# Routing inside an attention loop: new slot layout, fewer VectorE operations, router one step earlier

## What was changed

- `slots` is laid out rank by rank: slot = rank * 8 + expert instead of expert * 512 + rank; the expert phase reads rows with a stride of 8. The ranks' products carry the factor 8 in their constants and add the expert's number by one more product, so that a rank past the capacity lands past the end of `slots` without an operation of its own.
- The router's bias is added by a TensorE product; `max` and `max_index` read PSUM. The gate is stored as exp(top2 - top1) by ScalarE straight into the row, and 1/(1 + e) is taken in the expert phase. The token's number is written by GpSimd.
- Router products and rowT move from lag 5 to lag 4, routing stands ahead of x1_of, ranks and slot numbers from lag 6 to lag 5; the loop has 20 steps instead of 21. Half of the last batch's row is normalized by VectorE.

The diff, cut to its core:

```diff
-        STEPS = UNITS + 5
+        STEPS = UNITS + 4
...
-                rows = slots[e * CAP:(e + 1) * CAP, :].rearrange("(t p) r -> p t r", p=P)
+                rows = slots.rearrange("(t p e) r -> e p t r", p=P, e=E)[e]
...
-                    link(nc.gpsimd.tensor_tensor(rs_1[:, :], rs_1[:, :], eps_half[:, 0:2], ALU.pow))
-                    for i in range(2):
+                    nc.gpsimd.tensor_tensor(rs_1[:, :], rs_1[:, :], eps_half[:, 0:2], ALU.pow).then_inc(rs_1_ready, 1)
+                    pool.wait_ge(rs_1_ready, b + 1)
+                    for i in range(1 if b == NBATCH - 1 else 0, 2):
                         last = nc.gpsimd.tensor_scalar(nb_1[:, i:i + 1], mv_1[:, i, 0:1], rs_1[:, i:i + 1], -1.0, ALU.mult, ALU.mult)
                     last.then_inc(x1_rstd, 1)
-                if step == UNITS + 1:
-                    scatter(5, [1])
-                if (b := batch_at(step, 6)) is not None:
-                    scatter(b, [0])
+                if (b := batch_at(step, 5)) is not None:
+                    scatter(b, [0] if step == UNITS - 1 else range(2))
+                if (b := batch_at(step, 4)) is not None:
+                    pool.wait_ge(row_ready, b + 1)
+                    nc.gpsimd.iota(row[:, b % ROWS, :, TOKEN].bitcast(U32), pattern=[[P, 2]], base=2 * b * P,
+                                   channel_multiplier=1).then_inc(token_set, 1)
                 if (b := batch_at(step, 2)) is not None:
                     pool.wait_ge(h_stats, b + 1)
                     link(nc.gpsimd.tensor_scalar(rs_h[:, :], mv_h[:, :, 1], LN_EPS, None, ALU.add))
                     nc.gpsimd.tensor_tensor(rs_h[:, :], rs_h[:, :], eps_half[:, 0:2], ALU.pow).then_inc(h_rstd, 1)
-                if (b := batch_at(step, 6)) is not None and b != 5:
-                    scatter(b, [1])
+                if step == UNITS:
+                    scatter(5, [1])
...
-                act.wait_ge(picked, b + 1)
-                nc.scalar.activation(gexp[:, b % 2, :], gdiff[:, b % 2, :], ACT.Exp).then_inc(gexp_ready, 1)
+
+                act.wait_ge(topped, b + 1)
+                for i in range(2):
+                    last = nc.scalar.activation(row[:, b % ROWS, i, GATE:GATE + 1], top[:, i, 0:1], ACT.Exp,
+                                                bias=top[:, i, 1:2], scale=-1.0)
+                last.then_inc(gexp_ready, 1)
...
-                if (b := batch_at(step, 5)) is not None:
-                    act.wait_ge(row_turned, b + 1)
-                    if b >= 1:
-                        act.wait_ge(router_done, b)
-                    nc.scalar.activation(rowT[:, :, :], ps_r.rearrange("p (k s) -> p k s", k=KC), ACT.Copy).then_inc(rowT_ready, 1)
                 if 0 <= step - 1 < UNITS:
                     act.wait_ge(oT_done, step)
                     if step >= 2:
...
                     act.wait_ge(x1_rstd, b + 1)
                     if b >= ROWS:
                         act.wait_ge(rows_out[(b - ROWS) % 2], 64 * ((b - ROWS) // 2 + 1))
-                    for i in range(2):
+                    for i in range(1 if b == NBATCH - 1 else 0, 2):
                         last = nc.scalar.activation(row[:, b % ROWS, i, 0:D], x_all[:, 2 * b + i, :], ACT.Identity,
                                                     bias=nb_1[:, i:i + 1], scale=rs_1[:, i:i + 1])
                     last.then_inc(row_ready, 1)
                 if 2 <= step + 1 < UNITS:
                     diag_queries(step + 1)
-                if (b := batch_at(step, 6)) is not None and b <= 5:
-                    pair_exp(b)
                 if step + 1 < UNITS:
                     decay_exp(step + 1)
+                if (b := batch_at(step, 5)) is not None:
+                    pair_exp(b)
+                if (b := batch_at(step, 4)) is not None:
+                    act.wait_ge(row_turned, b + 1)
+                    if b >= 1:
+                        act.wait_ge(router_done, b)
+                    nc.scalar.activation(rowT[:, :, :], ps_r.rearrange("p (k s) -> p k s", k=KC), ACT.Copy).then_inc(rowT_ready, 1)
...
+            def routing(b):
+                dve.wait_ge(router_done, b + 1)
+                if b >= 1:
+                    dve.wait_ge(gexp_ready, b)
+                for i in range(2):
+                    last = nc.vector.max(top[:, i, :], ps_r[:, i * E:(i + 1) * E])
+                last.then_inc(topped, 1)
+                dve.wait_ge(topped, b + 1)
+                for i in range(2):
+                    last = nc.vector.max_index(topi[:, i, :], top[:, i, :], ps_r[:, i * E:(i + 1) * E])
+                link(last)
+                pair = row[:, b % ROWS, :, FIRST:FIRST + 2]
+                link(nc.vector.tensor_copy(pair, topi[:, :, 0:2]))
+                nc.vector.tensor_tensor(hot[:, :, :, :], iota_e[:, :].unsqueeze(1).unsqueeze(1).broadcast_to([P, 2, 2, E]),
+                                        pair.unsqueeze(3).broadcast_to([P, 2, 2, E]), ALU.is_equal).then_inc(picked, 1)
+                dve.wait_ge(picked, b + 1)
+                link(nc.vector.tensor_reduce(chosen[:, :], hot[:, :, :, :].rearrange("p i k e -> p e (i k)"), AX_X, ALU.add))
+                nc.vector.tensor_tensor(before[:, b + 1, :], before[:, b, :], chosen[:, :], ALU.add).then_inc(counted, 1)
+
+            def last_row_half():
+
+                b = NBATCH - 1
+                dve.wait_ge(rs_1_ready, b + 1)
+                dve.wait_ge(rows_out[(b - ROWS) % 2], 64 * ((b - ROWS) // 2 + 1))
+                nc.vector.tensor_scalar(row[:, b % ROWS, 0, 0:D], x_all[:, 2 * b, :], mv_1[:, 0, 0:1], rs_1[:, 0:1],
+                                        ALU.subtract, ALU.mult).then_inc(half_ready, 1)
+
             def slots_of(b):
                 dve.wait_ge(ranked, b + 1)
-                nc.vector.tensor_tensor(hotrank[:, :, :, :], hot[:, b % 2, :, :, :],
+                nc.vector.tensor_tensor(hotslot[:, :, :, :], hot[:, :, :, :],
                                         ps_r[:, 64:64 + 2 * E].rearrange("p (i e) -> p i e", i=2).unsqueeze(2)
                                         .broadcast_to([P, 2, 2, E]), ALU.mult).then_inc(hot_ranked, 1)
                 dve.wait_ge(hot_ranked, b + 1)
-                link(nc.vector.tensor_reduce(rank[:, :, :], hotrank[:, :, :, :], AX_X, ALU.add))
-                nc.vector.tensor_scalar(over[:, :, :], rank[:, :, :], float(CAP), DROPPED, ALU.is_ge, ALU.mult)
-                link(nc.vector.scalar_tensor_tensor(out=slot_f[:, :, :], in0=topf[:, b % 2, :, :], scalar=float(CAP),
-                                                    in1=rank[:, :, :], op0=ALU.mult, op1=ALU.add))
                 if b >= 2:
                     dve.wait_ge(rows_out[b % 2], 64 * (b // 2))
-                nc.vector.tensor_tensor(slot_i[:, b % 2, :].rearrange("p (i k) -> p i k", i=2), slot_f[:, :, :],
-                                        over[:, :, :], ALU.add)
-                dve.wait_ge(gexp_ready, b + 1)
-                rw = row[:, b % ROWS, :, :]
-                link(nc.vector.tensor_scalar(gdiff[:, b % 2, :], gexp[:, b % 2, :], 1.0, None, ALU.add))
-                link(nc.vector.reciprocal(rw[:, :, GATE], gdiff[:, b % 2, :]))
-                nc.vector.tensor_tensor(rw[:, :, GATE + 1], gexp[:, b % 2, :], rw[:, :, GATE], ALU.mult)
-                nc.vector.tensor_copy(rw[:, :, FIRST], topf[:, b % 2, :, 0])
-                nc.vector.tensor_copy(rw[:, :, TOKEN].bitcast(U32), token_id[:, 2 * b:2 * b + 2]).then_inc(placed, 1)
-
-            def routing(b):
-                dve.wait_ge(router_done, b + 1)
-                if b >= 2:
-                    dve.wait_ge(gexp_ready, b - 1)
-                    dve.wait_ge(placed, b - 1)
-                link(nc.vector.tensor_tensor(logits[:, :, :], ps_r[:, 0:2 * E].rearrange("p (i e) -> p i e", i=2),
-                                             br_b[:, :].unsqueeze(1).broadcast_to([P, 2, E]), ALU.add))
-                for i in range(2):
-                    last = nc.vector.max(top[:, i, :], logits[:, i, :])
-                link(last)
-                for i in range(2):
-                    last = nc.vector.max_index(topi[:, i, :], top[:, i, :], logits[:, i, :])
-                nc.vector.tensor_tensor(gdiff[:, b % 2, :], top[:, :, 1], top[:, :, 0], ALU.subtract)
-                link(last)
-                link(nc.vector.tensor_copy(topf[:, b % 2, :, :], topi[:, :, 0:2]))
-                link(nc.vector.tensor_tensor(hot[:, b % 2, :, :, :],
-                                             iota_e[:, :].unsqueeze(1).unsqueeze(1).broadcast_to([P, 2, 2, E]),
-                                             topf[:, b % 2, :, :].unsqueeze(3).broadcast_to([P, 2, 2, E]), ALU.is_equal))
-                if b >= 1:
-                    dve.wait_ge(ranked, b)
-                link(nc.vector.tensor_tensor(sel[:, :, :], hot[:, b % 2, :, 0, :], hot[:, b % 2, :, 1, :], ALU.add))
```

(106 more changed lines are left out.)

## The computation

```python
x = x + _L0_xattn_ref(_layernorm(x), ctx, ctx, ...)     # gated attention: C = qk * D_mat, h = C/(norm) @ v, layernorm
x = x + _L0_ffn_ref(_layernorm(x), Wr, br, W1, b1, W2, b2)
# inside _L0_ffn_ref, N = 2048, E = 8, K = 2, cap = 512:
logits = xf @ Wr + br
topv, topi = jax.lax.top_k(logits, K)
gates = jax.nn.softmax(topv, axis=-1)
sel = jax.nn.one_hot(topi, E, dtype=jnp.int32).sum(1)
rank = jnp.cumsum(sel, axis=0) - sel
keep = (sel > 0) & (rank < cap)
...                                                     # buf: token of each (expert, rank)
h = gelu(xg @ W1 + b1); out = h @ W2 + b2               # per expert, on its 512 slots
final = zeros.at[buf].add(out * gate)
```

## The kernel as it stood

| what | value |
|---|---|
| median of 3 runs | 375.26 us (373.89 to 375.37) |
| the profiled execution: time, span | 373.96 us, 372.2 us |
| busy over the span: TensorE, VectorE, ScalarE, GpSimd | 302.1, 237.4, 195.6, 202.8 us |
| 104.5 to 116.5 us (in the loop): TensorE, VectorE, ScalarE, GpSimd busy of 12.00 us | 9.99, 10.84, 7.30, 7.29 us |
| 155 to 170 us (tail of the loop): the same, of 15.00 us | 2.79, 2.23, 2.11, 6.07 us |
| granted TensorE clock at 60 to 141, 141 to 155, 155 to 170, 170 to 372 us | 1.00, 0.52, 0.50, 0.96 |
| VectorE, routing of a batch (L745 to L762) | 125.16 to 126.96 us |
| VectorE, slot numbers and gates of a batch (L720 to L738) | 128.44 to 129.93 us |
| the last slot numbers and gates ready | 157.62 us |

### One profiled run, no edit

One profiled execution on the slowest core, in us unless ns is written; L12 is line 12 of the kernel. 1 busy time (PEld: TensorE's weight loads), 2 busy tenths in 40 slices (PEclk: granted clock), 3 DMA queues, 4 the chain that ended last, 5 costly groups with the idle time before them and its releaser, 6 DMA issues.

```text
span 372.2 us, 6391 instructions
## 1 busy us (share of the span) xinstructions
PE 302.1 (81%) x2161; PEld 255.8 (69%) x2161; DVE 237.4 (64%) x633; ACT 195.6 (53%) x373; POOL 202.8 (54%) x272
## 2 busy tenths in 40 slices
PE   0696589898978762308999999999999999999970
PEld 0564357676666641306999998999989999998960
DVE  6751757999888998403665676765667656675320
ACT  1346556674676530303666665666656566665500
POOL 3460621337655574652833584855948559485670
PEclk9999569999999996555999999999999999999995
DMA  6940292002202212726535543455534542000110
GB/s 194 352 157 2 72 341 69 30 30 86 87 30 69 76 66 80 232 71 236 169 87 178 163 150 123 141 168 170 154 123 143 157 160 75 21 23 14 50 56 14
DMA packets 34248, 43.00 MB, mean 116 GB/s; under 512 B 4354, under 2 KB 27600, under 8 KB 34088
## 3 DMA queue, kind: packets, MB, share of 16 engines
q1 hardware_dynamic: 28648, 32.84, 27.9%
q0 software_dynamic: 4608, 9.53, 7.5%
q10 hardware_dynamic: 960, 0.23, 0.4%
HBM read 30.71 MB, written 14.81 MB: 122 GB/s over the span
## 4 chain that ended last, share of the span: by engine, by line
PE 60%; DVE 15%; issue 6%; POOL 6%; DMA 5%; ACT 3%; SPq 1%; POOLq 0%; DVEq 0%; ACTq 0%
PE ps_s L1116 25%; PE ps_a L1133 11%; PE ps_f L1133 5%; PE ps_o L1133 5%; DMA x_all<-in_x_dram 3%; POOL slots L420 3%; DVE cmat L831 3%; PE ps_x L1095 2%; PE ps_a L1147 2%; DVE x_all L811 1%; PE ps_f L944 1%; PE ps_o L1020 1%; PE ps_s L956 1%; DVE stat L795 1%; ACT row L574 1%
## 5 line engine op out<-in xcount | busy, mean ns | idle before, releaser
L888 DVE TENSOR_TENSOR w_lo<-w_raw,w_hi 128x512 fp32r<-128x512 f32 x56 | 44.7, 798 | 57.3 <-ACT w_hi L622 57.2
L616 ACT ACTIVATE g_f<-ps_s,b_cols 128x512 f32<-128x512 f32 x64 | 44.1, 688 | 63.5 <-PE ps_s L1116 63.2
L895 DVE TENSOR_TENSOR g_lo<-g_f,g_hi 128x512 fp32r<-128x512 f32 x64 | 50.8, 794 | 5.1 <-ACT g_hi L626 5.1
L1116 PE MATMUL ps_s<-x_hi,w_hi 128*128 128x512 f32 x128 | 52.1, 407 | 0.7 <-DVE x_lo L852 0.7
L481 POOL DMA_INDIRECT out_dram<-res,token x32 | 33.7, 1052 | 33.2 <-DVE res L879 26.4
L1116 PE MATMUL ps_s<-x_hi,w_lo 128*128 128x512 f32 x128 | 51.3, 401 | 0.0
L1116 PE MATMUL ps_s<-x_lo,w_hi 128*128 128x512 f32 x128 | 51.3, 400 | 0.0
L471 POOL DMA_INDIRECT acc<-out_dram,token x32 | 34.0, 1063 | 27.3 <-DMA out_dram<-res,token 19.0
L420 POOL DMA_INDIRECT slots<-row,slot_i x32 | 32.5, 1017 | 29.8 <-DVE row L738 22.9
L626 ACT ACTIVATE g_hi<-g_f 128x512 fp32r<-128x512 f32 x64 | 39.8, 622 | 0.3
L622 ACT ACTIVATE w_hi<-w_raw 128x512 fp32r<-128x512 f32 x56 | 34.8, 622 | 0.0
(11 more groups left out here) (214 smaller groups left out, 741.0 us busy)
## 6 DMA issues: line engine op xcount, KB each, us to landing
w_raw<-in_L_ffn_W_dram SPq DMA_DIRECT2D x64, 256.0 KB, 2.9
slots<-pad_row SPq DMA_DIRECT2D x1, 4160.0 KB, 15.6
xg<-slots SPq DMA_DIRECT2D x7, 520.0 KB, 3.9
x_all<-in_x_dram SPq DMA_DIRECT2D x4, 512.0 KB, 9.4
c_all<-in_ctx_dram SPq DMA_DIRECT2D x4, 512.0 KB, 9.9
out_dram<-x_all SPq DMA_DIRECT2D x8, 256.0 KB, 2.2
b_b<-in_L_ffn_b_dram SPq DMA_DIRECT2D x1, 1024.0 KB, 6.4
xg<-slots SPq DMA_DIRECT2D x4, 130.0 KB, 2.2
```

Of the source, the lines that this page charges most:

```text
L616: nc.scalar.activation(g_f[:, g % 3, :], ps_s[:, (g % 2) * CAP:(g % 2 + 1) * CAP], ACT.Gelu, bias=b1_cols[:, g:g + 1]).then_inc(gelu_done, 1)
L888: nc.vector.tensor_tensor(w_lo[(e + 1) % 2][:, j, :], w_raw[:, j, :], w_hi[(e + 1) % 2][:, j, :].bitcast(F32), ALU.subtract).then_inc(w_lo ...
L895: nc.vector.tensor_tensor(g_lo[:, g % HJ, :], g_f[:, g % 3, :], g_hi[:, g % HJ, :].bitcast(F32), ALU.subtract).then_inc(g_lo_ready, 1)
L1116: last = mm(bank, a, b[:, s, k, :], start=(n == 0), stop=(n == 3 * KC - 1))
```

## Forecast, written ahead of the run

The prediction took a longer ring through TensorE's wait for rowT to bound the attention loop: 375.3 + 7.2 (five rounds) + 2.7 (step 3 to 5) - 1.8 (tail) = 383.4 us, predicted as 383, range 374 to 388.

## On the chip

Run time went up by 8.4%.

The changed kernel took 405.98 us (median of 4 runs, 405.31 to 406.7) beside 374.7 us for the kernel before (4 runs): a ratio of 1.0836, 95% interval 1.0801 to 1.0871. It is slower by about 31 us. The spans of the two profiled executions are 403.7 and 372.2 us.

The account below looks back on a forecast made before the run.

Parts of the forecast that it names:

- a ring from one odd cmat to the next: Attention loop: router's products wait for rowT ahead of attend and scores, so odd cmats follow each other in 13.2 us.
- The size of a round: Attention loop, two steps per batch: 13.45 us from one odd cmat to the next instead of 12.0, five times.
- 1.0 plus 0.2 us for the bias: TensorE in each round: router's products take 1.0 us, and the added bias products about 0.2 us.
- The 0.25 us added for the ranks: Attention loop: TensorE's wait for ranks ahead of log_decay may add some tenths, so 13.2 us was taken as 13.45.
- The round from step 3 to 5: First lengthened round, still without the routing: 11.7 us instead of 9.05, costing 2.7 us more.
- The path of the ring: Attention loop: routing delays x1_of, GpSimd's rstd, row and decay by 1.45 us; then rowT, router, attend, scores, cmat.
- The tail: After the last rounds: VectorE's cuts and half the last row bring the last slot numbers about 1.8 us sooner.
- VectorE's saving: Attention loop: shorter slot arithmetic and routing take about 1.4 us a round off VectorE, which turns into waiting for scores.
- The expert phase: The phase after the attention loop and tail: claimed unchanged.
- The strongest way to the other side: Rounds shrink by VectorE's 1.1 to 1.4 us, six times, tail 1.8: near 366.5 us; faster by over 0.5%: chance 0.17.

## Review

### Why the prediction was right in direction and far too small

The prediction was 383 us with a range of 374 to 388; 406.0 us were measured against 374.7. The main cause is the place of two groups of products in TensorE's program: the router's products, which wait for the transposed row (rowT), now stand ahead of the next step's attend and scores, and the ranks, which wait for the choice of experts, ahead of log_decay. The waits make a round longer, and TensorE's clock falls in it. With both groups put back behind scores and turn_back the kernel took 375.9 us. A round is the time from one odd-step cmat (VectorE's product of scores and decay) to the next.

- That the router's products, moved ahead of the next attend and scores, would make TensorE wait for rowT and close a ring from one odd cmat to the next: right, and it is the main cause of the outcome. With the router's products and the ranks put back behind scores and turn_back, everything else left as changed, the kernel took 375.9 us against 373.8 before, 30 us less than the changed kernel. With the router alone put back it took 387.3 us, with the ranks alone put back 399.7 us. And the kernel before with nothing but rowT, the turning of row and the router's products moved sooner took 386.0 us against 373.4. The trace shows the wait itself: the router's products of the changed kernel started at 125.14, 0.06 us behind the end of rowT, and the scores that the odd cmat needed at 127.87.
- The size of a round, 13.45 us against 12.0: this is the term that was mis-sized. It measured 16.81 us. The durations in its sum were all read from rows at a granted clock of 1.00, and nothing in it asked whether the clock would hold. In the changed kernel the clock fell to a mean of 0.72 in these rounds: TensorE idled 2.4 us of each for the choice of experts, at 0.50 in the round read, and log_decay after it took 2 x 1.03 us instead of 0.62 and 0.61, scores 2.08 us instead of 1.14. With TensorE's idle time filled by products that nobody reads, and the order unchanged, the clock was 1.00 and a round took 13.60 us, 0.15 us off the forecast. So the fall of the clock is worth 3.2 us a round, 16 us over the five, and 16.8 us of the whole kernel's 31 (406.0 against 389.2 us).
- That the forecast round and the one at full clock agree so closely is in part luck. The router's products were put at 1.0 plus 0.2 us for the bias; at full clock they took 1.8 us (114.68 to 116.45), so this term was too small by 0.6. The 0.25 us added for the ranks and small excesses in the steps ahead of the router made up for most of it.
- The round from step 3 to 5, forecast at 11.7 us: 15.08 us measured at clock 0.77, 12.12 us with the idle time filled at 1.00. The same miss: 3 us by the clock, and 0.4 by the rest.
- The path of the ring was right at full clock and another at the lower one. The prediction led it over x1_of, GpSimd's rstd and row, with "some tenths" for the wait for the ranks. In the trace row began at 121.82 though its input was ready at 119.39; it stood behind the copy of ps_o, and this behind an attend that TensorE had put behind the wait for the ranks. The wait for the choice of experts was the first link there. With the idle time filled and the clock at 1.00 that copy ended at 111.38 and GpSimd's last operation at 111.31, so the two paths tie. With the ranks alone put back and the clock at 0.77, a round only fell from 16.81 to 15.91 us and row started 0.03 us behind GpSimd's last operation.
- The tail, forecast 1.8 us shorter: it was 2.0 us longer (38.87 against 36.85 us). The last slot numbers were ready 25.9 us behind the last cmat (189.92 - 164.03), 23.8 before (157.62 - 133.81). The forecast took the cuts of VectorE's own work and left out what was put ahead of it. The joining of the last heads began 8.4 us behind the last cmat instead of 6.7 (172.41 - 164.03 against 140.52 - 133.81), as the attend and turn_back ahead of it now stood behind the wait for the choice of experts, and TensorE's clock was 0.50 from the last cmat to the expert phase. Then the routing of batch 6, now ahead of the last x1_of, waited 0.72 us for the router's products (the last ended at 176.97) and worked 1.7 us, so that the last x1_of began 14.75 us behind the last cmat instead of 11.3. The shorter routing and slot arithmetic gave back only part of these 3.4 us. Rows of the changed kernel from the heads to that x1_of:

```profile
172.41 0.43 DVE L774 TENSOR_TENSOR o_sb<-ps_x,f_sb 128x264 f32<-128x264 f32 x1 [3.20 <-PE ps_x L1041]
...
175.47 0.88 DVE L795 SCALAR_TENSOR_TENSOR h_sb<-h_sb,mv_h,lns 128x256 f32<-128x256 f32 x2
...
175.95 1.02 PE L1082 MATMUL ps_x<-wr_sb,rowT 128*128 128x8 f32 x4
...
177.06 0.25 DVE L724 MAX8 top<-ps_x 128x8 f32<-128x8 f32 x2 [0.72 <-DVE h_sb L795]
...
178.78 0.87 DVE L804 SCALAR_TENSOR_TENSOR x_all<-h_sb,rs_h,x_all 128x256 f32<-128x256 f32 x2
```

- VectorE's saving, about 1.4 us a round: it came as 1.1 to 1.2 us (48.7 us of work in five rounds against 54.7), and all of it turned into waiting.
- The expert phase, forecast unchanged: 200.8 us against 201.5.
- The strongest way to the other side, a kernel at 366.5 us if the wait did not reach scores: even with both groups put back the kernel took 375.9 us. VectorE's work in the five rounds was 49.2 us instead of 54.7, but TensorE was then busy for 59.35 of 60.95 us, and its clock fell in three of the five rounds (to a mean of 0.87 in each). From the windows of these rounds I estimate the falls at 1.7 us each, 5 us of the 6 that rounds of 11 us would have brought. That the saving on VectorE would come through was an error too, and the clock is the larger part of it.

In the trace attend, whose cmat was ready at 114.37, started at 119.44, behind everything that stood ahead of it in TensorE's program. The Trainium skill, "TensorE: Matmul & The Clock Gate", section "Step-by-step: what each phase is for", says that matmuls stay in program order and that only weight loads are pulled ahead; the trace agrees.

The granted clock of the changed kernel's rounds lay between 0.50 and 1.00, and the same scores took 2.08 or 1.13 us (127.87 and 121.20). The Trainium skill, the same page, section "What's actually happening", states that the throttled state is the default and that activity releases it; by that rule filling the idle time should bring the clock back, and the run with filled idle time agrees (1.00 against 0.72). TensorE's busy time alone does not tell when the clock falls, though: with both groups put back it was busy for all of the 5.00 us before 102.20, and then the clock fell to 0.50.

### What to carry to other kernels

Where every engine runs its program in order, a product put one step sooner brings its wait with it: before moving it, follow the ring from what it waits for back to what now stands behind it, on every engine it crosses, and count both rings if two are near in length. Put the wait for a long chain behind the work that the next step's critical operation needs, even if that makes the product itself later. And price a changed round at both clock levels, whether or not the order adds idle time to TensorE; a few products into a free PSUM bank in that idle time tell on the chip which share of a loss is order and which is clock.

### What was not expected of the hardware

TensorE's busy share says little about its clock. Over the five rounds it was busy for 84% of the time both in the kernel before (50.19 of 59.69 us) and in the changed one (70.35 of 84.03 us), yet the granted clock was 1.00 in the one and 0.72 in the other. With both groups of products put back behind scores and turn_back it was busy for 97% (59.35 of 60.95 us) and the clock was 0.92: it fell three times, once behind 5.00 us of unbroken work. What makes it fall stays open. And adding work made the kernel faster: 32 products that nobody reads, up to 1.5 us of them at a time, took 16.8 us off the changed kernel's time.
